# Routed rows of a mixture of experts: turned on TensorE, or by quarter moves and 32x32 turns on VectorE

## The edit

- Normalised rows are stored in another order of features: GpSimd copies each tile into `by_quarter` before its store. A quarter of 128 stored features holds the features that four 32x32 squares need.
- TensorE's `x_T` is gone. SyncE issues 16 moves per unit from SBUF to SBUF, which bring row quarter b, feature quarter a to the partitions of quarter a in `xq`, in runs of 512 bytes. VectorE turns 32x32 squares of it into `xT_raw`, which shares its place with `xT_lo`; ScalarE copies the high part, VectorE takes the low part.
- The outputs of blocks 0 to 2 are all evacuated by ScalarE; VectorE keeps the short fourth block.
- The order of steps on VectorE and ScalarE is new: results that TensorE waits for come ahead of weight splits. The loop of GpSimd gathers when the unit's rows are split, no longer when they are transposed.

```diff
@@ GpSimd, once per tile of the input
+            for t in range(TILES):
+                pool.wait_ge(s_xn, t + 1)
+                if t >= 4:
+                    pool.wait_ge(s_xns[t % 4], 16 * (t // 4))
+                g.tensor_copy(by_quarter[:, t % 4, :].rearrange("p (a s i) -> p a s i", a=QUARTERS, s=DC),
+                              rows[:, t % 4, :].rearrange("p (a i s) -> p a s i", a=QUARTERS, s=DC)
+                              ).then_inc(s_byq, 1)
@@ SyncE
+            def quarters(u):
+
+                par, last = u % 2, blocks(u) - 1
+                for t in range(blocks(u)):
+                    sp.wait_ge(s_gat[par][t], 16 * (rank_of(u) // 2 + 1))
+                for a_ in range(QUARTERS):
+                    for b in range(QUARTERS):
+                        n = blocks(u) if b * SQ < block_rows(u, last) else last
+                        sp.dma_start(xq[par][a_ * SQ:(a_ + 1) * SQ, 0:n, b, :],
+                                     xe[b * SQ:(b + 1) * SQ, 4 * par:4 * par + n, a_ * P:(a_ + 1) * P]
+                                     ).then_inc(s_xq[par], 16)
...
+                if t == TILES - TPB:
+                    quarters(SH)
+                    quarters(SH + 1)
...
-            for r in range(2, E):
+            rank_set(2, SPLITS * 2)
+            for r in range(3, E):
+                quarters(SH + r - 1)
                 rank_set(r, SPLITS * r)
+            quarters(UNITS - 1)
@@ GpSimd, routed units
-                    pool.wait_ge(s_tx, blocks_before(u + 1))
+                    pool.wait_ge(s_xt, B + blocks_before(u + 1))
                     gather(u + 2)
@@ VectorE
+            def squares(u, t):
+
+                n = gather_rows(u, t)
+                if t == 0:
+                    dve.wait_ge(s_ud, 3 * (u - 1))
+                    dve.wait_ge(s_xq[u % 2], 16 * QUARTERS * QUARTERS * (rank_of(u) // 2 + 1))
+                v.transpose(
+                    xT_raw[u % 2][:, :, t * P:t * P + n].rearrange("p s (b j) -> p b s j", j=SQ),
+                    xq[u % 2][:, t, 0:n // SQ, :].rearrange("p b (s i) -> p b s i", s=DC)
+                ).then_inc(s_sq, 1)
@@ VectorE, one unit
                 if u > 0:
                     mult(3 * u)
...
-                if nxt is not None:
-                    xt_lo(nxt, 0)
+                if early is not None:
+                    squares(early, 0)
+                if u > 0:
+                    h_lo(3 * u)
                 if split is not None:
                     w_lo_piece(split, GATE)
-                if u > SH:
-                    y_out(u - 1, 1)
-                if u > 0:
-                    h_lo(3 * u)
-                if u > SH and blocks(u - 1) > 3:
-                    y_out(u - 1, 3)
+                if early is not None:
+                    xt_lo(early, 0)
+                    squares(early, 1)
+                if split is not None:
+                    w_lo_piece(split, UP)
+                if early is not None:
+                    xt_lo(early, 1)
+                if u > SH and ends_half(u - 1):
+                    y_half(u - 1)
...
+                if early is not None:
+                    squares(early, 2)
                 mult(3 * u + 1)
+                if early is not None:
+                    xt_lo(early, 2)
+                h_lo(3 * u + 1)
+                if early is not None and blocks(early) > 3:
+                    squares(early, 3)
+                if split is not None:
+                    w_lo_piece(split, WIDE_GU)
+                    w_lo_piece(split, NARROW_GU)
+                if early is not None and blocks(early) > 3:
+                    xt_lo(early, 3)
+                if u == SH - 1:
+                    for t in range(blocks(nxt)):
+                        squares(nxt, t)
...
                 wide_h(u)
+                if split is not None:
+                    w_lo_piece(split, DOWN)
                 narrow_sum(u)
                 narrow_h(u)
                 h_lo(3 * u + 2)
@@ TensorE, one unit
                 gate_up(u, 0)
                 if u == 0:
                     out_proj(3)
-                if nxt is not None:
-                    x_T(nxt, 0)
                 if u > 0:
                     down(u - 1, 2)
-                if nxt is not None:
-                    x_T(nxt, 1)
                 gate_up(u, 1)
-                if nxt is not None:
-                    x_T(nxt, 2)
                 down(u, 0)
-                if nxt is not None and blocks(nxt) > 3:
-                    x_T(nxt, 3)
```

More of the change, by code:

```diff
@@ L54 @@
 HALF = P // 2
+SQ = 32
+QUARTERS = P // SQ
 MAINB = HEAVY * NB_BIG + (E - HEAVY) * NB_SMALL
@@ L83, in blocks_before, with gather_rows @@
     return sum(blocks(i) for i in range(SH, u))
+def gather_rows(u, t):
+    return -(-block_rows(u, t) // SQ) * SQ
 def ends_half(u):
@@ L128, in build @@
         ENDS = 2 * KB
-        sb("arena", [P, (2 * RAW + 4 * XT + ENDS) // 4])
+        HT = 4 * KB
+        sb("arena", [P, (2 * RAW + 4 * XT + ENDS + 2 * HT) // 4])
         def at(name, shape, dt, offset):
@@ L138, in build @@
         xT_lo = [at(f"xT_lo{i}", [P, DC, S], F32R, 2 * RAW + (2 * i + 1) * XT) for i in range(2)]
+        xT_raw = [at(f"xT_raw{i}", [P, DC, S], F32, 2 * RAW + (2 * i + 1) * XT) for i in range(2)]
         first4 = at("first4", [P, 4, D], F32, 2 * RAW)
@@ L144, in build @@
         hT_end = at("hT_end", [P, 2, P], F32R, 2 * RAW + 4 * XT)
+        hT_hi, hT_lo = (at(name, [P, 2, S], F32R, 2 * RAW + 4 * XT + ENDS + i * HT)
+                        for i, name in enumerate(("hT_hi", "hT_lo")))
+        by_quarter = at("by_quarter", [P, 4, D], F32, 2 * RAW + 4 * XT + ENDS)
         w_hi = sb("w_hi", [P, 2, W_ALL], F32R)
@@ L189, in build @@
         swt = sb("swt", [P, 1])
-        xe = xnT[:, 0:2].rearrange("p b c s -> p (b c) s")
+        xe = xnT[:, 2:4].rearrange("p b c s -> p (b c) s")
+        xq = [xnT[:, i].rearrange("p t (b d) -> p t b d", d=P) for i in range(2)]
         y_sb = [rows[:, i, :] for i in range(4)]
@@ L230, in build @@
         s_xn = sem("xn_ready")
+        s_byq = sem("features_by_quarter")
         s_xns = [sem(f"xn_stored{i}") for i in range(4)]
@@ L269, in build @@
         s_gat = [[sem(f"gathered{i}_{t}") for t in range(4)] for i in range(2)]
+        s_xq = [sem(f"quarters_loaded{i}") for i in range(2)]
+        s_sq = sem("squares_turned")
+        s_xg = sem("extra_gathered")
+        s_xgn = sem("extra_rows_in_order")
         s_scat = sem("scattered")
@@ L333, in act_y @@
         def act_y(u, t):
[L335 to L340, removed]
+            return (NB_BIG - 1) * rank_of(u) + t + 1
         @block.sync
@@ L381, in store_xn @@
             def store_xn(t):
-                sp.wait_ge(s_xn, t + 1)
-                sp.dma_start(tile_rows(xn_rows, t), rows[:, t % 4, :]).then_inc(s_xns[t % 4], 16)
+                sp.wait_ge(s_byq, t + 1)
+                sp.dma_start(tile_rows(xn_rows, t), by_quarter[:, t % 4, :]).then_inc(s_xns[t % 4], 16)
             for t in range(4):
@@ L513, in gather @@
                 for t in range(blocks(u)):
-                    n, col = block_rows(u, t), column(u, t)
+                    n, col = gather_rows(u, t), column(u, t)
                     pool.indirect_dma_start(
@@ L524, in scatter @@
                     n, col = block_rows(u, t), column(u, t)
-                    if t % 2 == 0:
+                    if t < NB_BIG - 1:
                         pool.wait_ge(s_ya, act_y(u, t))
                     else:
-                        pool.wait_ge(s_yv, dve_y(u, t))
+                        pool.wait_ge(s_yv, rank_of(u) + 1)
                     pool.indirect_dma_start(
@@ L537, in _ @@
                 pool.wait_ge(s_xns[i], 16 * TILES // 4)
-            pool.wait_ge(s_xt, 2)
+            pool.wait_ge(s_xt, B)
             gather(SH)
@@ L564, in _ @@
                     wait(s_gi, 3 * k + 3)
-                    wait(s_tx, k + XB_ALL)
+                    wait(s_xt, k + B + XB_ALL)
                     pool.indirect_dma_start(
@@ L568, in _ @@
                         in_offset=bass.IndirectOffsetOnAxis(ap=gidx[:], axis=0),
-                        bounds_check=ROWS - 1).then_inc(s_gat[0][0], 16)
-                    wait(s_ya, k + 2 * E + 1)
+                        bounds_check=ROWS - 1).then_inc(s_xg, 16)
+                    wait(s_xg, 16 * k + 16)
+                    g.tensor_copy(xe[:, 1, :].rearrange("p (a i s) -> p a s i", a=QUARTERS, s=DC),
+                                  xe[:, 0, :].rearrange("p (a s i) -> p a s i", a=QUARTERS, s=DC)
+                                  ).then_inc(s_xgn, 1)
+                    wait(s_ya, k + (NB_BIG - 1) * E + 1)
                     pool.indirect_dma_start(
@@ L609, in normalise @@
                     if t >= 4:
-                        act.wait_ge(s_xns[t % 4], 16 * (t // 4))
+                        act.wait_ge(s_byq, t - 3)
                         act.wait_ge(s_xnt, t - 3)
@@ L730, in xt_hi @@
                 n = block_rows(u, t)
```

(85 more changed lines are left out.)

7 lines of the change are left out of this document (removed).

## The program it belongs to

```python
xn = _layernorm(x)                                   # (4, 512, 512)
# attention part
projected = einsum('bsd,ed->bse', xn, W_in)
state = d * state + (1 - d) * projected_t            # over the tokens, d = sigmoid(decay)
attn = einsum('bsd,ed->bse', stacked, W_out) + bias
# experts: T = 2048 tokens, D = 512, F = 352, E = 32 experts, top 6
scores = softmax(x2d @ wg_router.T); topk_w, topk_idx = top_k(scores, 6)
xe = tokens of each expert                           # (E, C, D)
g = einsum('ecd,edf->ecf', xe, w_gate); u = einsum('ecd,edf->ecf', xe, w_up)
ye = einsum('ecf,efd->ecd', silu(g) * u, w_down)
y = sum over the 6 choices of topk_w * ye
sh = silu(x2d @ ws_gate) * (x2d @ ws_up) @ ws_down   # shared expert, width 704
out = x + attn + y + sh
```

## Baseline

| | before |
|---|---|
| median of 3 runs | 1084.87 us (1083.23 to 1090.4) |
| profiled execution, its time | 1084.12 us |
| its span in the trace | 1082.4 us |
| TensorE matmul busy | 1004.5 us, 93% |
| TensorE weight load busy | 896.6 us, 83% |
| VectorE busy | 609.3 us, 56% |
| ScalarE busy | 472.7 us, 44% |
| GpSimd busy | 442.7 us, 41% |
| transfers | 155.37 MB in 65801 packets |

### One profiled run, no edit

One profiled execution on the slowest core, in us unless ns is written; L12 is line 12 of the kernel. 1 busy time (PEld: TensorE's weight loads), 2 busy tenths in 40 slices (PEclk: granted clock), 3 DMA queues, 4 the chain that ended last, 5 costly groups with the idle time before them and its releaser, 6 DMA issues.

```text
span 1082.4 us, 14305 instructions
## 1 busy us (share of the span) xinstructions
PE 1004.5 (93%) x5043; PEld 896.6 (83%) x5044; DVE 609.3 (56%) x1009; ACT 472.7 (44%) x810; POOL 442.7 (41%) x350
## 2 busy tenths in 40 slices
PE   5999899539999999999999999999999999999993
PEld 4998687328777788889999999999999999999992
DVE  4778876114345456555666556655665655657551
ACT  4532431012211245455565555645655645556441
POOL 3000006744552223554455544554453543535432
PEclk9999999759999999999999999999999999999997
DMA  8406153002022327777567765777577676776633
GB/s 290 157 20 224 49 196 104 1 1 79 6 74 93 117 86 224 187 192 181 145 155 173 213 171 142 160 187 207 147 197 218 151 222 179 183 223 154 151 37 47
DMA packets 65801, 155.37 MB, mean 144 GB/s; under 512 B 10917, under 2 KB 12965, under 8 KB 65729
## 3 DMA queue, kind: packets, MB, share of 16 engines
q1 hardware_dynamic: 37632, 97.66, 26.1%
q0 software_dynamic: 26704, 54.35, 26.0%
q10 hardware_dynamic: 1392, 2.43, 0.7%
HBM read 113.56 MB, written 40.85 MB: 143 GB/s over the span
## 4 chain that ended last, share of the span: by engine, by line
PE 82%; DVE 9%; issue 4%; ACT 1%; DMA 1%; another core or an unknown queue 1%; POOL 0%; DVEq 0%; POOLq 0%; ACTq 0%
PE p_gu L866 14%; PE p_gu L868 14%; PE p_gu L867 14%; PE p_y L866 9%; PE p_y L867 9%; PE p_y L868 9%; PE p_tx L1046 5%; PE p_gu L946 3%; PE p_gu L944 3%; DVE w_lo L1134 2%; DMA raw<-L_attn_W_in 1%; PE p_y L1012 1%; PE p_y L1010 1%; DVE scan L1380 1%
## 5 line engine op out<-in xcount | busy, mean ns | idle before, releaser
L529 POOL DMA_INDIRECT out<-rows,ids x112 | 213.7, 1908 | 300.1 <-ACT rows L589 247.4
L866 PE MATMUL p_gu<-xT_hi,w_hi 128*128 128x512 f32 (+12 forms) x800 | 287.1, 359 | 9.8 <-issue 8.6
L867 PE MATMUL p_gu<-xT_lo,w_hi 128*128 128x512 f32 (+12 forms) x800 | 282.8, 353 | 8.2 <-issue 8.2
L868 PE MATMUL p_gu<-xT_hi,w_lo 128*128 128x512 f32 (+12 forms) x800 | 283.1, 354 | 6.1 <-issue 6.1
L503 POOL DMA_INDIRECT slot_table<-pay,slot_i x96 | 100.1, 1043 | 221.7 <-DVE slot_i L1304 193.7
L866 PEld LDWEIGHTS p_gu<-xT_hi,w_hi 128*128 128x128 f32 x800 | 152.4, 191 | 22.7 <-issue 11.8
L633 ACT ACTIVATE sg<-p_gu 128x512 f32<-128x512 f32 (+24 forms) x120 | 62.0, 517 | 240.5 <-PE p_gu L868 165.2
L867 PEld LDWEIGHTS p_gu<-xT_lo,w_hi 128*128 128x128 f32 x800 | 151.8, 190 | 17.9 <-issue 8.7
L1134 DVE TENSOR_TENSOR w_lo<-raw,w_hi 128x1024 fp32r<-128x1024 f32 (+2 forms) x136 | 163.3, 1222 | 5.1 <-ACT w_hi L589 4.1
L866 PE MATMUL p_y<-w_hi,hT_hi 128*128 128x512 f32 (+1 forms) x384 | 156.9, 409 | 8.0 <-DVE hT_lo L1134 4.7
L868 PEld LDWEIGHTS p_gu<-xT_hi,w_lo 128*128 128x128 f32 x800 | 151.5, 189 | 14.9 <-issue 7.5
(11 more groups left out here) (178 smaller groups left out, 1260.1 us busy)
## 6 DMA issues: line engine op xcount, KB each, us to landing
raw<-L_ffn_w_gate SPq DMA_DIRECT2D x32, 704.0 KB
raw<-L_ffn_w_up SPq DMA_DIRECT2D x32, 704.0 KB
raw<-L_ffn_w_down SPq DMA_DIRECT2D x32, 512.0 KB
out<-rows SPq DMA_DIRECT2D x28, 256.0 KB, 2.0
xring<-L_attn_x SPq DMA_DIRECT2D x24, 256.0 KB, 3.9
raw<-L_ffn_w_down SPq DMA_DIRECT2D x32, 192.0 KB
xn_rows<-rows SPq DMA_DIRECT2D x16, 256.0 KB, 4.0
xring<-out SPq DMA_DIRECT2D x16, 256.0 KB, 4.6
```

What stands on the lines that cost most here:

```text
L529: pool.indirect_dma_start(out=out[:, :], in_=y_sb[t][0:n, :], in_offset=None, out_offset=bass.IndirectOffsetOnAxis(ap=ids[0:n, col:col + 1 ...
L866: t_.matmul(dst, stat[0], mov[0], start=first, stop=False)
L867: t_.matmul(dst, stat[0], mov[1], start=False, stop=False)
L868: return t_.matmul(dst, stat[1], mov[0], start=False, stop=last)
```

## On the chip

The kernel now needs 4.9% less time.

| | before | after |
|---|---|---|
| median | 1084.73 us, 10 runs (1081.82 to 1091.07) | 1036.64 us, 10 runs (1024.19 to 1044.18) |
| profiled execution, its span | 1082.4 us | 1026.6 us |

The ratio is 0.9508, 95% interval 0.9466 to 0.955: the kernel is 4.9% faster.

What follows compares the result with a forecast made beforehand. TensorE was taken to set the pace of the routed stage, busy 99.55 of 100 us. The terms summed as 1084.9 - 50 + 2 + 3 + 5 + 1 = 1046 us, range 1030 to 1075.

Steps and rivals of the forecast that it cites:

- The saving of 44 to 53 us: TensorE in the routed stage: removing 112 sets of four transpositions, 0.39 to 0.47 us each, saves 44 to 53 us.
- The order of steps on VectorE and ScalarE, forecast as a loss of 2 us: VectorE and ScalarE: their order of work was made for TensorE's waits, so 2 us are counted lost.
- VectorE had room by its busy share: VectorE, busy 58.4 of 100 us, can take three or four more passes of about 0.7 us per 22 us unit.
- Late quarters at 3 us: Moves on the transfer engines: occasional late quarters cost 3 us, as quarters have only about half a unit of slack.
- the first routed unit at 5 us: Start of the routed stage: gathers, sixteen moves and turns must all follow the table without slack, about 5 us once.
- 16 + 5 of 22 us a unit: Transfer engines: busy some 16 of 22 us per unit, they get 5 us more from the moves and just fit.
- A packet of 512 bytes at 0.05 us: Transfer engines: each of about 1,600 512-byte moves per unit takes an estimated 0.05 us, adding 5 us a unit.
- the other way to end: Transfers: packets at 0.1 us make units 26 us and bound the stage, about 1190 us; chance of slower 0.07.
- A pass of VectorE over 128x512 at 0.7 us: VectorE, turning rows per block: one pass over 128x512 takes about 0.7 us.
- The last unit's evacuations at 1 us: End of the kernel: the last unit's evacuations, all on ScalarE, cost 1 us.

## Afterwards

### Why the prediction was right

**Main cause.** The kernel went from 1084.73 to 1036.64 us because 112 sets of four transpositions left TensorE's stream, which bounds the routed stage (108 of them lie in that stage), at a price in late moves that is much smaller. Leaving the transpositions out of the kernel before, with nothing in their place, shortened the stage by 57.7 us (671.4 to 613.7). Putting useless ones back beside the change lengthened it by 39.9 us (629.7 to 669.6). The new moves cost 15.9 us: with a quarter of them the stage took 613.7 us instead of 629.7. The stage as a whole went from 671.4 to 629.7 us, which is the difference of the two, 41.8 us. The useless transpositions cost less than 57.7 us because they wait for nobody, and because in the longer stage fewer moves came late (between 400 and 960 us VectorE waited for moves once, 5.3 us, instead of 13 times).

The forecast of 1046 us came within 10 us of 1036.64, partly by luck: it took the saving about 8 us too small and what the moves cost about 8 us too small as well (8 forecast, 15.9 measured), and these two cancel.

**The saving of 44 to 53 us, forecast as 50.** The mechanism was right, the size low by about 8 us. A set costs 0.39 us to the next product and 0.09 us in the spacing behind it, 0.48 in all, 52 us for the 108 in the stage. Useless sets that wait for nobody came to 53.5 us: 669.6 us against 613.7 with a quarter of the moves, less 2.4 us of other waits. The other 4.2 us up to 57.7 are a wait of TensorE until its one PSUM tile for turned rows was empty. In the kernel before the last product ahead of a unit's fourth set began at 615.54 us and the set at 616.02, 0.48 us later where 0.23 is usual:

```profile
615.54 0.39 PE L1012 MATMUL p_y<-w_lo,hT_end 128*128 128x512 f32 x1
616.02 0.72 PE L1046 MATMUL p_tx<-ident,xnT 128*128 128x128 f32 x4
```

15 of the sets in the stage are fourth sets; their extra gaps add up to 4.2 us. The forecast had 0.47 us a set as its upper price and nothing for this wait.

**The order of steps on VectorE and ScalarE, forecast as a loss of 2 us.** Nothing of that kind is left: without late moves TensorE was busy 560.00 of 560 us. But the forecast took the order for a detail, and it isn't one. With the moves and VectorE's turns in the old order the kernel took 1126.66 us, 3.5% more than before, since the low part of h came late: 26 waits of TensorE between 400 and 1000 us, 53.4 us together, and behind 10 of them products at about half the pace for some microseconds. With the new order and the turns left on TensorE it took 1103.23 us, 2.1% more, since the emptying of the PSUM tile had moved back (29.4 us of waits, 31 times). The new path for the rows and the new order are each a loss alone; the gain needs both. In both runs the share of evacuations went with the order; no run parts the two. Where nothing is turned the order is worth nothing in the routed stage: units of 408 rows take 20.11 us with either, and 22.36 in the kernel before. That VectorE had room by its busy share (58.4 of 100 us) was true and did not decide it: in the old order with the moves it was busy 67.18 of 100 us and TensorE waited all the same.

**Late quarters at 3 us, the first routed unit at 5 us.** The forecast put 3 us on moved quarters that come late now and then, and 5 us on the first routed unit, whose gathers, moves and turns follow one another. Both kinds came, and both were too small. Of the 15.9 us above the 613.7 of the kernels without late moves, 11.0 lie in the first two routed units and 4.9 in all later ones. With all 16 issues of a unit, each for one block's rows, only 5.6 us were left, all of it in the first two units; so the full bytes add 10.3 us. TensorE's waits in the first two units are 2.62 and 3.17 us, the second behind VectorE's 6.80 us for a quarter. Much of the rest is slow products behind each wait: the granted clock, 1.00 in the steady part, was 0.64 from 379.8 to 388 us and 0.60 from 422.7 to 427 us. The forecast had the transfers at 16 + 5 of 22 us a unit and called that a fit. It was one only in part: from 432 to 700 us, at a share of 0.91, TensorE waited for nothing, and from 700 to 960 us, at 0.96, it waited three times, each right behind a wait of VectorE for a move of 2.9 us or more.

**A packet of 512 bytes at 0.05 us.** It took less. In the kernel after, the 51840 packets of 512 bytes took 1803 us of engine time, 0.035 us each, or 3.5 us of the 16 engines in each unit where 5 were forecast. That is why the other way to end, packets of 0.1 us and a stage bound by transfers at 1190 us, did not come. It was nearer than it looks: the transfer share reached 0.97 between 800 and 900 us. The Trainium skill (DMA: Bandwidth & Descriptors, section Specifications) puts the least transfer at line rate at 512 bytes. By that rule a 512-byte packet would run at the rate of a large one; the trace agrees only in part, with 512 bytes in 0.035 us, 14.7 GB/s an engine, against 21.6 GB/s for all packets of that queue before (97.66 MB in 26.1% of 16 x 1082.4 us).

**A pass of VectorE over 128x512 at 0.7 us.** The turn took 0.70 us in the timeline. The Trainium skill (VectorE: DVE Perf Modes, section The three transpose paths) says that VectorE turns blocks of 32x32 only, which is why quarters have to be moved first. Its table gives TensorE 390 ns for one turn of 128x128 in bf16; here four of them in float32 took 0.39 us of TensorE's stream, so a single latency would have overrated the saving fourfold.

**The last unit's evacuations at 1 us.** From TensorE's last product to the end it is 17.4 us before and 17.2 after: nothing.

**The part ahead of the stage.** The terms as measured give 1084.7 - 57.7 + 15.9 = 1042.9 us, and the median is 1036.64. The profiled executions differ ahead of the stage by 13.8 us (it began at 393.5 and at 379.8 us). The kernel without turns has the code of the kernel before up to the last shared unit, and in its trace the stage began at 378.9 us. The four sets of transpositions ahead of the stage cost some 3 us in the trace of before; the other 11 us between these two traces came without a change of the code. So a difference of about this size comes between executions. Whether the new order gives a few microseconds in the shared units as well isn't settled: no run changed the order there alone.

Also left open: whether the order or the share of evacuations matters more, and whether an order between the two tried would let the late quarters pass unseen.

### What to carry to other kernels

Where one engine is busy without gaps, each of its slots that another path can take is worth its full spacing in the stream, and also the waits that its buffer caused; read both from the starts of neighbouring instructions, not from the duration of one. Moved work has to be put in the lists of the engines that get it so that nothing the bound engine waits for stands behind it: the same moves were worth 4.9% in one order and cost 3.5% in another. When transfers pay for it, look at their share stretch by stretch: here late moves reached TensorE where it was 0.96 and not where it was 0.91 or 0.81. And look at the start of the stage by itself, where nothing has a lead yet: 11.0 of the 15.9 us lay there.

### What was not expected of the hardware

Between about 198 and 245 us, in the shared units and in the traces of all eight kernels of this case, TensorE starts most products 0.7 to 2.8 us apart, up to 4.2, although nothing holds them up that the trace shows. It had been busy 8.95 of 10 us ahead of that in the kernel before (190 to 200 us) and 10.00 in the kernel after (200 to 210). The granted clock falls to 0.50 there, the lower of the two levels (1.2 GHz), which is far from enough to explain it: a product of 512 columns took 0.58 us, and the rest is idle. The kernel before:

```profile
221.28 0.58 PE L868 MATMUL p_gu<-xT_hi,w_lo 128*128 128x512 f32 x1 [2.22 <-issue]
224.09 0.58 PE L866 MATMUL p_gu<-xT_hi,w_hi 128*128 128x512 f32 x1 [2.22 <-issue]
226.88 0.59 PE L867 MATMUL p_gu<-xT_lo,w_hi 128*128 128x512 f32 x1 [2.21 <-issue]
```

In the kernel before it ran from 198 to 237 us, in the kernel after from 212 to 243. Its cause wasn't looked for; since it changes in length from trace to trace, the routed stage was compared by itself.

SyncE needed 0.60 us (median of 512) to issue a move between partitions with three dimensions on each side, where the loads of the routed gate and up weights took it 0.34 and 0.37 us (medians in the kernel after). The loads of the shared gate and up weights took 0.62 us, though, so what makes an issue long isn't shown.
